# The first head group of an attention lead-in: transposed scores ahead of the next group's queries, two query copies moved to ScalarE, two weight splits moved back

## The chip, the cores and the metric

The kernel is one decoder block (attention, a routed feed-forward layer, a mixture of experts) and runs on the 8 cores of one Trainium2 chip, launched once. Each core handles one half of the tokens of one of four sequences, and the cores do not exchange anything. The metric is device microseconds of the slowest core; the median of the kernel before is 95.21 us over 3 runs (95.20 to 95.22). TensorE (PE in the profile) multiplies matrices, VectorE (DVE), ScalarE (ACT) and GpSimd (POOL) work elementwise, SyncE (SP) starts transfers. Each engine executes its own list of instructions in the order in which it is written, and waits on semaphores where an instruction needs another engine's result.

## The reference, cut to what matters

Three residual layers follow each other. The change lies in the first, a causal attention with 16 query heads, 4 key/value heads and two softmaxes per head:

```python
q = (x @ Wq).reshape(B, T, 16, 32)        # T = 256; x is the layer norm of the input
k, v = ...                                # 4 heads; each serves 4 query heads
q1, q2 = rope(q[..., :16]), rope(q[..., 16:])
k1, k2 = rope(k[..., :16]), rope(k[..., 16:])
a1 = softmax(q1 @ k1.T * scale + causal_mask)
a2 = softmax(q2 @ k2.T * scale + causal_mask)
out = (a1 - lam * a2) @ v                 # lam from four small vectors
out = groupnorm(out) * (1 - LAMBDA_INIT) @ Wo
x = x + out
x = x + expert_of_token(layernorm(x), ctx)            # 4 experts, chosen by the token id
x = x + moe(layernorm(x)) + shared_ffn(layernorm(x))  # 8 experts, top 2, and one shared, with biases
```

The third layer's weights are used as a high and a low part (the split of each weight piece: a rounded copy, and what the copy left out).

## The kernel before, in words

There are four head groups `g` (NG = 4); each has one key/value head and its four query heads. There are two token tiles `t` of 128 tokens. For one group the work is:

1. `queries(g, t)` (TensorE, four 128x128 matmuls, L1146): turns the split queries in `stack_q` so that the head dimension lies on the partitions, into a bank of PSUM; a copy to `qt` follows on ScalarE (`queries`, L556) for t = 0, or on VectorE (`queries`, L816) for those bank uses that the table `QUERIES_DVE` names.
2. `scores(g, i)`, i = 0 to 5 (TensorE, a mask matmul L1170 and one or two score matmuls L1173): plain scores, two of the first token tile, four of the second. `maxima(g, i)` (VectorE, L827) takes the negated row maxima of each.
3. `shift(g, t)` (GpSimd, L420 and L422) writes these maxima, split in two parts, into spare columns of `stack_q`. `shifted(g, t)` (TensorE, L1146 again) turns the queries a second time, now with their maxima in them; ScalarE copies them to `qt` (`shifted`, L570).
4. `scores_t(g, i, l)` (TensorE, L1188): six transposed score products a group, already less the maximum. ScalarE takes their exponential (`exps`, L581) into `probs`; GpSimd clears the masked halves (`past`, L448).
5. `outputs(g)` (TensorE, L1197 to L1220) sums and weighs them one group later; `invert` and `normalise` (VectorE) finish.

The queries of groups 1, 2 and 3 have to be made first: `projection` (TensorE, L1119), `later_products(j)` (VectorE, L774 and L775), `rotated(j)` (GpSimd, L412), `later_high(j)` (ScalarE, L532) and `later_low(j)` (VectorE, L780), for j = 2, 3, 4 in this order. `queries(1, t)`, `queries(2, t)` and `queries(3, t)` on TensorE wait for `later_low` of j = 2, 3 and 4.

Transposed queries and transposed scores share three banks of PSUM in a ring (`ring_use`, `query_use` give each its number). TensorE may write use k only once use k - 3 has been read:

```python
if k >= len(B_RING):
    pe.wait_ge(*taken(k - len(B_RING)))
```

and a transposed score product also waits for the copy of its shifted queries:

```python
pe.wait_ge(*taken(k - len(B_RING)))
pe.wait_ge(*taken(ring_use(g, (TR_0, TR_1)[t])))
```

The order on every engine is written out by hand: the calls at the end of each engine's block set it (L595 to L621 on ScalarE, L891 to L939 on VectorE, L451 to L484 on GpSimd, L1253 to L1317 on TensorE). Into this order are laid the splits of the third layer's weights: ScalarE makes the high part (`high_piece`, L587; `sgu_hi` is the first), GpSimd the low part (`low`, L307). The biases of the shared layer are split in the same way (`bias_rows`, L609 on ScalarE, L483 on GpSimd). In the list of the kernel, `low` on VectorE (L780) is the low part of the queries, which is another function than `low` on GpSimd.

Of the kernel before, what the change touches and what calls it, by code (L numbers as in the profile page):

```python
# [27 lines left out]
P = 128  # L28
# [3 lines left out]
REP = H // KV  # L32
# [33 lines left out]
def build(nc, a, out):  # L66
    ctx = ExitStack()
    with ctx:
# [172 lines left out]
        QUERIES_DVE = (1, 3, 13, 23)  # L241

        def ring_use(g, i):
            return 4 + 10 * min(g, 2) + 8 * max(g - 2, 0) + i

        def query_use(g, t):
            return 2 * g + t if g < 2 else ring_use(g - 2, QUERY + t)
# [94 lines left out]
        def _(pool):  # L342
# [117 lines left out]
            for g in range(NG):  # L460
# [8 lines left out]
                for i in ((0,), (1,), (2,), ())[g]:  # L469
                    low(i)  # L470
# [9 lines left out]
                if g == 0:  # L480

# [36 lines left out]
        def _(act):  # L518
# [34 lines left out]
            def queries(g, k):  # L553

                act.wait_ge(a_tr, k + 1)
                act.activation(qt[:, REP * g:REP * (g + 1), 0:P], ring_bank(k).rearrange("p (h s) -> p h s", h=REP), ACT.Copy  # L556
                               ).then_inc(a_taken, 1)
# [37 lines left out]
            queries(0, query_use(0, 0))  # L595
            keys(1)
            act.wait_ge(lam_sum, 1)
# [3 lines left out]
            queries(1, query_use(1, 0))  # L601
            for g in range(NG):
                shifted(g, 0)
                exps(g, 0)
                shifted(g, 1)
                if g == 0:

                    act.wait_ge(s_bias, 32)
                    act.activation(bias_rows[:, :], bias_in[:, 0, :], ACT.Copy).then_inc(b_bias_hi, 1)  # L609
                if g == 0:  # L610
                    later_high(3)
                    act.wait_ge(s_sgu, 16)
# [3 lines left out]
                for i in (range(0, 1), range(1, 3), range(3, 5), range(0))[g]:  # L616
                    high_piece(i)
                exps(g, 1)
                exps(g, 2)
                if g + 2 < NG:  # L620
                    queries(g + 2, query_use(g + 2, 0))  # L621
# [92 lines left out]
        def _(dve):  # L714
# [187 lines left out]
            queries(0)  # L902
            dve.wait_ge(lam_exp, 1)
            mark(dve.tensor_tensor(lam[:, 4:5], lam[:, 3:4], lam[:, 2:3], ALU.subtract))
            later_low(2)
            settle()
            dve.tensor_scalar(lam[:, 5:6], lam[:, 4:5], -LAMBDA_INIT, None, ALU.add).then_inc(lam_ready, 1)
            maxima(0, 2)
            maxima(0, 3)
            queries(1)  # L910
# [3 lines left out]
            for g in range(NG):  # L914
# [5 lines left out]
                if g < NG - 2:  # L920
                    later_low(3 + g)
# [9 lines left out]
                if g + 1 < NG:  # L931
                    for i in range(3, S_USES):
                        maxima(g + 1, i)
                if g + 2 < NG:
# [158 lines left out]
        def _(pe):  # L1093
# [171 lines left out]
            pe.wait_ge(s_w3, 16)  # L1265
            projection(0, 2)
# [282 lines left out]
```

## Time and profile before

| | us |
|---|---|
| median of 3 runs | 95.21 |
| the profiled execution, its own time | 95.11 |
| its span, from the first to the last instruction (slowest core) | 93.4 |
| spans of the other cores | 92.8 to 93.2 |
| TensorE busy in the span | 85.0 (91%) |
| VectorE, GpSimd, ScalarE busy | 68.3, 59.7, 48.2 |

About 1.7 us of the profiled execution's time lie outside the span. The granted clock of TensorE is 1.000 on seven cores and 0.999 on one. In the profile a matmul's end is modelled, so that a busy engine may also be one that waits a little inside the modelled end; the start of an instruction is the surer number. A group "x4" may join several instructions of one form; a matmul in full 32-bit precision stands as two records, so a projection of two instructions is an "x4".

### The profile page before, as it was taken

How to read it: one execution, taken by the hardware profiler on the slowest of the kernel's cores; microseconds unless marked ns; L12 is line 12 of the kernel's file. 1: busy time of each engine (PE TensorE's matmuls, PEld its weight loads, DVE VectorE, ACT ScalarE, POOL GpSimd, SP SyncE). 2: the span in 40 equal slices, each digit the busy share in tenths (PEclk: the TensorE clock that was granted, in tenths of full speed). 3: DMA queues.
4: the chain of work that ended last, by engine and by line, in shares of the span. 5: the costliest groups of instructions: out<-in, count | busy, mean ns of one | idle time of the engine just before them, and what ended most of it. 6: DMA issues, size and time to landing. Idle time of an engine off the chain costs nothing.

```text
span 93.4 us, 1753 instructions; the slowest of 8 cores (92.8 to 93.4 us)
## 1 busy us (share of the span) xinstructions
PE 85.0 (91%) x606; PEld 61.1 (65%) x606; DVE 68.3 (73%) x175; ACT 48.2 (52%) x99; POOL 59.7 (64%) x97
## 2 busy tenths in 40 slices
PE   3998799699779999999999999989899999999970
PEld 1447588477439558945464456759685879999950
DVE  5935886999898589969976999697634586856510
ACT  0503388024996989593766905442590753563300
POOL 5990695403999998799596564559993799700000
DMA  2979999999994000000000000000000000000001
GB/s 30 295 195 289 323 320 312 331 323 322 334 350 155 1 0 0 0 7 4 0 7 0 0 0 0 0 0 7 0 0 0 0 0 4 0 7 0 0 0 56
DMA packets 5393, 8.58 MB, mean 92 GB/s; under 512 B 548, under 2 KB 4229, under 8 KB 5384
## 3 DMA queue, kind: packets, MB, share of 16 engines
q1 hardware_dynamic: 4808, 8.06, 27.0%
q10 hardware_dynamic: 576, 0.41, 1.6%
q8 instruction: 5, 0.08, 0.3%
q14 instruction: 4, 0.03, 0.1%
HBM read 8.33 MB, written 0.13 MB: 91 GB/s over the span
## 4 chain that ended last, share of the span: by engine, by line
PE 78%; DVE 10%; ACT 6%; issue 2%; POOL 1%; DVEq 0%
PE bank L1146 8%; PE bank L1097 7%; PE bank L1188 6%; PE bank L1390 6%; PE bank L1391 5%; PE bank L1173 4%; PE bank L1217 4%; PE bank L1342 4%; PE bank L1351 4%; PE bank L1119 3%; PE bank L1170 3%; PE bank L1197 3%; PE bank L1396 3%; PE bank L1332 2%; PE bank L1220 2%; PE bank L1110 2%
## 5 line engine op out<-in xcount | busy, mean ns | idle before, releaser
L827 DVE TENSOR_REDUCE nmax<-bank 128x2 f32<-128x512 f32 (+1 forms) x24 | 15.3, 679 | 1.5 <-PE bank L1173 1.5
L581 ACT ACTIVATE probs<-bank 128x512 f32<-128x512 f32 x24 | 13.0, 593 | 6.2 <-PE bank L1188 6.2
L307 POOL TENSOR_TENSOR gu_lo<-gu,gu_hi 128x704 fp32r<-128x704 f32 x8 | 13.3, 1681 | 0.5 <-DVE y L966 0.5
L1173 PE MATMUL bank<-kt,qt 128*128 128x256 f32 (+1 forms) x32 | 11.6, 426 | 0.0
L1188 PE MATMUL bank<-qt,kt 128*128 128x512 f32 x24 | 10.1, 459 | 1.0 <-ACT probs L581 0.5
L1097 PE MATMUL bank<-filler 128*128 128x512 bf16 x26 | 8.6, 456 | 1.5 <-DVE filler L731 1.5
L1146 PEld LDWEIGHTS bank<-ident_r,stack_q 128*128 128x128 f32 x64 | 8.5, 190 | 1.8 <-issue 0.6
L1146 PE MATMUL bank<-ident_r,stack_q 128*128 128x128 f32 x64 | 9.1, 275 | 0.3 <-DVE stack_q L780 0.2
L1170 PE MATMUL bank<-mask,ident_b 128*128 128x256 bf16 (+1 forms) x24 | 7.6, 317 | 0.7 <-DVE qt L816 0.7
L448 POOL TENSOR_SCALAR_AFFINE_SELECT probs<-probs 128x512 f32<-128x512 f32 x12 | 7.4, 640 | 0.0
L685 ACT ACTIVATE gate_t<-bank,half_b 128x176 f32<-128x176 f32 (+1 forms) x9 | 3.8, 425 | 6.0 <-PE bank L1396 5.8
L1119 PE MATMUL bank<-w_pairs,xt 128*128 128x256 f32 x24 | 6.3, 390 | 0.6 <-DVE xt L750 0.6
L420 POOL TENSOR_SCALAR stack_q<-nmax 128x8 fp32r<-128x8 f32 x8 | 1.9, 239 | 7.5 <-DVE nmax L827 7.5
L307 POOL TENSOR_TENSOR dn_lo<-dn,dn_hi 128x1024 fp32r<-128x1024 f32 (+1 forms) x3 | 6.5, 2205 | 0.0
L1173 PEld LDWEIGHTS bank<-kt,qt 128*128 128x128 f32 x32 | 6.3, 197 | 0.3
L587 ACT ACTIVATE gu_hi<-gu 128x704 fp32r<-128x704 f32 x8 | 6.2, 789 | 0.0
L1188 PEld LDWEIGHTS bank<-qt,kt 128*128 128x128 f32 x24 | 4.4, 191 | 2.6 <-ACT probs L581 0.8
L1097 PEld LDWEIGHTS bank<-filler 128*128 128x128 bf16 x26 | 2.8, 117 | 4.4 <-issue 2.0
L570 ACT ACTIVATE qt<-bank 128x512 fp32r<-128x512 f32 x8 | 4.8, 604 | 1.6 <-PE bank L1146 1.6
L1390 PE MATMUL bank<-gu_hi,xnt 128*128 128x352 f32 x16 | 5.6, 347 | 0.0
L1027 DVE SCALAR_TENSOR_TENSOR gate_a<-gate_t,bank 128x176 f32<-128x176 f32 (+1 forms) x9 | 3.2, 357 | 3.0 <-ACT gate_t L685 2.9
L1119 PEld LDWEIGHTS bank<-w_pairs,xt 128*128 128x128 f32 x24 | 4.2, 190 | 1.7 <-DMA w_pairs<-dram_w_pairs 1.3
(196 smaller groups left out, 219.7 us busy)
## 6 DMA issues: line engine op xcount, KB each, us to landing
gu<-dram_gu SPq DMA_DIRECT2D x4, 704.0 KB, 14.5
dn<-dram_dn SPq DMA_DIRECT2D x1, 1664.0 KB, 19.2
ct<-dram_ctx SPq DMA_DIRECT2D x1, 1024.0 KB, 10.9
sgu<-dram_sgu SPq DMA_DIRECT2D x1, 712.0 KB, 11.1
w_pairs<-dram_w_pairs SPq DMA_DIRECT2D x2, 256.0 KB, 5.5
wo<-dram_wo SPq DMA_DIRECT2D x1, 512.0 KB, 8.4
xt<-dram_xt SPq DMA_DIRECT2D x1, 256.0 KB, 3.0
w_pairs<-dram_w_pairs ACTq DMA_DIRECT2D x1, 256.0 KB, 5.2
```

Of the source, the lines that this page charges most:

```text
L307: return engine.tensor_tensor(lo, w, hi.bitcast(F32), ALU.subtract)
L448: pool.affine_select(block, block, [[0, REP], [1, P]], ALU.is_ge, 0.0, base=0, channel_multiplier=-1).then_inc(a_kept, 1)
L581: act.activation(prob(g, s, t, l), ring_bank(k).rearrange("p (h s) -> p h s", h=REP), ACT.Exp, scale=DH ** -0.5).then_inc(a_taken, 1)
L587: act.activation(hi, w, ACT.Copy).then_inc(w_hi, 1)
L827: dve.tensor_reduce(out, score_bank(g, i).rearrange("p (m s) -> p m s", m=n), AX_X, ALU.max, negate=True).then_inc(a_max, 1)
L1097: pe.matmul(bank[:, b, :], filler[:, 0:P], filler[:, :], start=True, stop=True)
L1119: last = pe.matmul(dst, xt[:, c, t * P:(t + 1) * P], w_pairs[:, k, c, :], start=c == 0, stop=c == ND - 1)
L1146: last = pe.matmul(ring_bank(k)[:, h * P:(h + 1) * P], stack_q[:, t, REP * g + h, :, :, :].rearrange("p l v d -> p (l v d)"), ident_r[:, : ...
L1170: pe.matmul(diagonal, ident_b[:, :], mask[:, :].unsqueeze(1).to_broadcast([P, 2 * len(heads), P]), start=True, stop=False, skip_group_chec ...
L1173: last = pe.matmul(o[:, j, :, :], qt[:, REP * g + h, t * P:(t + 1) * P], kt[:, :, g, 0:n], start=False, stop=True, skip_group_check=True)
L1188: pe.matmul(o, kt[:, l, g, s * P:(s + 1) * P], qt[:, REP * g:REP * (g + 1), t * P:(t + 1) * P], start=not masked, stop=True, skip_group_ch ...
L1390: pe.matmul(o, lhs, rhs[0], start=start, stop=False, skip_group_check=True)
```

## The change

On TensorE, group 0 goes on at once: its scores come before the third pair of projections, `shifted(0, 0)` comes between its scores, and its first two transposed scores come ahead of `queries(1, 0)` and `queries(1, 1)`. Then come `shifted(0, 1)` and the rest of group 0's transposed scores among the scores of group 1. The ring numbers of group 0 follow the new order. From group 1 on, TensorE's order is as before.

ScalarE takes over the copies of `queries(0, 1)` and `queries(1, 1)`, which VectorE made before. `later_high(3)` goes from before `exps(0, 1)` to behind it. The first weight split (`sgu_hi`) and the split of the biases leave their place between `shifted(0, 1)` and `exps(0, 1)` and now come behind the copy of `queries(2, 0)`.

On VectorE `later_low(2)` goes behind `maxima(0, 3)`, and `later_low(3)` from before `maxima(1, 3)` to behind `maxima(1, 5)`. On GpSimd the low part of the first weight piece goes behind `past(0, 2)`.

ScalarE, from the copy of the first shifted queries of group 0 (`shifted(0, 0)`, which writes `qt`) to that of group 1. `probs` are the exponentials, `qt` the copied queries, `stack_q` is `later_high(3)`. Before:

```order
L570 ACTIVATE qt<-bank 128x4x128
L581 ACTIVATE probs<-bank 128x4x128 x2
L570 ACTIVATE qt<-bank 128x4x128
L609 ACTIVATE bias_rows<-bias_in 3x704
L532 ACTIVATE stack_q<-qk,rstd_a 128x16x16 x2
L587 ACTIVATE sgu_hi<-sgu 128x712
L581 ACTIVATE probs<-bank 128x4x128 x4
L556 ACTIVATE qt<-bank 128x4x128
L570 ACTIVATE qt<-bank 128x4x128
```

and now (L560 is `queries`, L574 `shifted`):

```order
L574 ACTIVATE qt<-bank 128x4x128
L585 ACTIVATE probs<-bank 128x4x128 x2
L560 ACTIVATE qt<-bank 128x4x128 x2
L574 ACTIVATE qt<-bank 128x4x128
L585 ACTIVATE probs<-bank 128x4x128 x2
L535 ACTIVATE stack_q<-qk,rstd_a 128x16x16 x2
L585 ACTIVATE probs<-bank 128x4x128 x2
L560 ACTIVATE qt<-bank 128x4x128
L591 ACTIVATE sgu_hi<-sgu 128x712
L629 ACTIVATE bias_rows<-bias_in 3x704
L574 ACTIVATE qt<-bank 128x4x128
```

`sgu_hi` and `bias_rows` now stand between the copy of `queries(2, 0)` and that of `shifted(1, 0)`, and two copies for group 1 stand behind the first two exponentials.

VectorE, from the first maxima of group 1 to the copy of `queries(2, 1)` (`nmax` are the maxima, `rope` is `later_products(4)`, `stack_q` is `later_low(3)`). Before:

```order
L827 TENSOR_REDUCE nmax<-bank 128x4 x2
L827 TENSOR_REDUCE nmax<-bank 128x2
L774 TENSOR_TENSOR rope<-bank,table 128x2x128
L775 TENSOR_TENSOR rope<-bank,table 128x2x128
L780 SCALAR_TENSOR_TENSOR stack_q<-qk,rstd_a,stack_q 128x8x16 x2
L827 TENSOR_REDUCE nmax<-bank 128x2 x3
L816 CAST qt<-bank 128x4x128
```

and now:

```order
L835 TENSOR_REDUCE nmax<-bank 128x4 x2
L835 TENSOR_REDUCE nmax<-bank 128x2
L782 TENSOR_TENSOR rope<-bank,table 128x2x128
L783 TENSOR_TENSOR rope<-bank,table 128x2x128
L835 TENSOR_REDUCE nmax<-bank 128x2 x3
L788 SCALAR_TENSOR_TENSOR stack_q<-qk,rstd_a,stack_q 128x8x16 x2
L824 CAST qt<-bank 128x4x128
```

`later_low(3)` and the three last maxima of group 1 have changed places.

The diff, cut to its core:

```diff
-        QUERIES_DVE = (1, 3, 13, 23)
+        QUERIES_DVE = (13, 23)
         def ring_use(g, i):
+            if g == 0:
+                return i + (2 if i < TR_1 else 4)
             return 4 + 10 * min(g, 2) + 8 * max(g - 2, 0) + i
         def query_use(g, t):
-            return 2 * g + t if g < 2 else ring_use(g - 2, QUERY + t)
+            return 5 * g + t if g < 2 else ring_use(g - 2, QUERY + t)
...
# GpSimd, loop over g
-                for i in ((0,), (1,), (2,), ())[g]:
-                    low(i)
+                if 0 < g < NG - 1:
+                    low(g)
...
                 if g == 0:
+                    low(0)
                     pool.wait_ge(b_bias_hi, 1)
...
# ScalarE
-            queries(0, query_use(0, 0))
+            queries(0, 0)
             keys(1)
+            queries(0, 1)
...
             later_high(2)
-            queries(1, query_use(1, 0))
             for g in range(NG):
                 shifted(g, 0)
                 exps(g, 0)
+                if g == 0:
+                    for t in range(NT):
+                        queries(1, t)
                 shifted(g, 1)
-                if g == 0:
-                    act.wait_ge(s_bias, 32)
-                    act.activation(bias_rows[:, :], bias_in[:, 0, :], ACT.Copy).then_inc(b_bias_hi, 1)
-                if g == 0:
-                    later_high(3)
-                    act.wait_ge(s_sgu, 16)
...
-                for i in (range(0, 1), range(1, 3), range(3, 5), range(0))[g]:
+                for i in (range(0), range(1, 3), range(3, 5), range(0))[g]:
                     high_piece(i)
                 exps(g, 1)
+                if g == 0:
+                    later_high(3)
                 exps(g, 2)
                 if g + 2 < NG:
-                    queries(g + 2, query_use(g + 2, 0))
+                    queries(g + 2, 0)
+                if g == 0:
+                    act.wait_ge(s_sgu, 16)
+                    high_piece(0)
+                    act.wait_ge(s_bias, 32)
+                    act.activation(bias_rows[:, :], bias_in[:, 0, :], ACT.Copy).then_inc(b_bias_hi, 1)
...
# VectorE
             maxima(0, 1)
-            queries(0)
...
+            maxima(0, 2)
+            maxima(0, 3)
             later_low(2)
...
-            maxima(0, 2)
-            maxima(0, 3)
-            queries(1)
             maxima(0, 4)
...
-                if g < NG - 2:
-                    later_low(3 + g)
+                if g == 1:
+                    later_low(4)
...
                     for i in range(3, S_USES):
                         maxima(g + 1, i)
+                if g == 0:
+                    later_low(3)
                 if g + 2 < NG:
                     queries(g + 2)
...
# TensorE
-            pe.wait_ge(s_w3, 16)
-            projection(0, 2)
             pe.wait_ge(a_kt0, 1)
             pe.wait_ge(a_kt1, 1)
             scores(0, 0)
             scores(0, 1)
-            projection(1, 2).then_inc(a_proj, 1)
             pe.wait_ge(a_kt0, NT)
             pe.wait_ge(a_kt1, NT)
             scores(0, 2)
+            pe.wait_ge(s_w3, 16)
+            projection(0, 2)
             scores(0, 3)
-            queries(1, 0)
-            queries(1, 1)
+            shifted(0, 0)
             scores(0, 4)
+            projection(1, 2).then_inc(a_proj, 1)
             scores(0, 5)
-            for g in range(NG - 1):
+            for l in range(2):
+                scores_t(0, 0, l)
+            for t in range(NT):
+                queries(1, t)
+            shifted(0, 1)
+            scores(1, 0)
+            scores(1, 1)
+            scores_t(0, 1, 0)
+            scores(1, 2)
+            scores_t(0, 1, 1)
+            scores_t(0, 2, 0)
+            scores(1, 3)
+            scores_t(0, 2, 1)
+            scores(1, 4)
+            scores(1, 5)
+            for t in range(NT):
+                queries(2, t)
+            for g in range(1, NG - 1):
                 shifted(g, 0)
...
```

## Rows read from the trace of the kernel before

**Rows 1.** Windows: busy us by engine, granted clock, DMA share, GB/s.

```profile
29.00:37.60 8.60, 8.60 (x86) 6.01 (x85) 7.04 (x13) 7.20 (x13) 7.83 (x12) 1.00 0.04 13
```

**Rows 2.** Timeline of TensorE: start, us, engine, line, what, idle before it.

```profile
14.66 1.08 PE L1119 MATMUL bank<-w_pairs,xt 128*128 128x256 f32 x4
15.57 0.38 PE L1170 MATMUL bank<-mask,ident_b 128*128 128x512 bf16 x1
...
16.49 1.03 PE L1119 MATMUL bank<-w_pairs,xt 128*128 128x256 f32 x4
18.25 0.27 PE L1170 MATMUL bank<-mask,ident_b 128*128 128x256 bf16 x1 [0.74 <-DVE qt L816]
...
18.60 0.28 PE L1170 MATMUL bank<-mask,ident_b 128*128 128x256 bf16 x1
...
24.52 0.47 PE L1188 MATMUL bank<-qt,kt 128*128 128x512 f32 x1 [0.49 <-ACT qt L570]
...
27.62 1.59 PE L1146 MATMUL bank<-ident_r,stack_q 128*128 128x128 f32 x12
...
29.98 0.70 PE L1188 MATMUL bank<-qt,kt 128*128 128x512 f32 x2
```

**Rows 3.** Timeline of ScalarE, same columns.

```profile
23.78 0.60 ACT L570 ACTIVATE qt<-bank 128x512 fp32r<-128x512 f32 x1
24.25 0.78 ACT L609 ACTIVATE bias_rows<-bias_in 3x704 fp32r<-3x704 f32 x1
...
25.73 0.78 ACT L587 ACTIVATE sgu_hi<-sgu 128x712 fp32r<-128x712 f32 x1
26.42 2.00 ACT L581 ACTIVATE probs<-bank 128x512 f32<-128x512 f32 x4
28.33 0.57 ACT L556 ACTIVATE qt<-bank 128x512 fp32r<-128x512 f32 x1
29.24 0.60 ACT L570 ACTIVATE qt<-bank 128x512 fp32r<-128x512 f32 x1 [0.34 <-PE bank L1146]
30.49 1.09 ACT L581 ACTIVATE probs<-bank 128x512 f32<-128x512 f32 x2 [0.65 <-PE bank L1188]
```

**Rows 4.** Timeline of VectorE, same columns.

```profile
14.80 0.69 DVE L809 CAST kt<-bank 64x512 fp32r<-64x512 f32 x1
16.22 1.29 DVE L827 TENSOR_REDUCE nmax<-bank 128x4 f32<-128x512 f32 x2 [0.72 <-PE bank L1173]
...
22.91 1.87 DVE L827 TENSOR_REDUCE nmax<-bank 128x4 f32<-128x512 f32 x3
24.70 0.41 DVE L774 TENSOR_TENSOR rope<-bank,table 128x256 f32<-128x256 f32 x1
...
25.86 1.09 DVE L780 SCALAR_TENSOR_TENSOR stack_q<-qk,rstd_a,stack_q 128x128 fp32r<-128x128 f32 x2 [0.41 <-ACT stack_q L532]
```

**Rows 5.** `later_low(4)`, from the same timeline.

```profile
32.89 0.62 DVE L780 SCALAR_TENSOR_TENSOR stack_q<-qk,rstd_a,stack_q 128x128 fp32r<-128x128 f32 x2 [0.72 <-ACT stack_q L532]
```

**Rows 6.** Timeline of GpSimd, same columns.

```profile
17.60 0.25 POOL L420 TENSOR_SCALAR stack_q<-nmax 128x8 fp32r<-128x8 f32 x1 [2.02 <-DVE nmax L827]
17.93 0.21 POOL L422 TENSOR_TENSOR stack_q<-nmax,stack_q 128x8 fp32r<-128x8 f32 x1
...
24.75 1.23 POOL L448 TENSOR_SCALAR_AFFINE_SELECT probs<-probs 128x512 f32<-128x512 f32 x2
25.95 0.85 POOL L412 TENSOR_TENSOR qk<-rope 128x256 f32<-128x256 f32 x1
26.76 1.09 POOL L405 TENSOR_TENSOR half_routed<-routed,const 128x512 f32<-128x512 f32 x1
...
32.83 0.23 POOL L420 TENSOR_SCALAR stack_q<-nmax 128x8 fp32r<-128x8 f32 x1
```

**Rows 7.** TensorE's first filler products, at the start of its timeline.

```profile
1.51 3.60 PE L1097 MATMUL bank<-filler 128*128 128x512 bf16 x8 [1.51 <-DVE filler L731]
```

**Rows 8.** The same fillers late, from the chain of waits: start, us, what.

```profile
55.73 1.53 PE bank L1097 x7
```

More of the change, by code:

```diff
@@ L551, in keys, with queries @@
                                bank[0:64, KT_BANK[t], :].rearrange("p (g s) -> p g s", g=KV), ACT.Copy).then_inc(a_kt0, 1)
-            def queries(g, k):
+            def queries(g, t):
+                k = query_use(g, t)
                 act.wait_ge(a_tr, k + 1)
-                act.activation(qt[:, REP * g:REP * (g + 1), 0:P], ring_bank(k).rearrange("p (h s) -> p h s", h=REP), ACT.Copy
+                act.activation(qt[:, REP * g:REP * (g + 1), t * P:(t + 1) * P], ring_bank(k).rearrange("p (h s) -> p h s", h=REP), ACT.Copy
                                ).then_inc(a_taken, 1)
@@ L1274, in _ @@
             scores(0, 2)
+            pe.wait_ge(s_w3, 16)
+            projection(0, 2)
             scores(0, 3)
-            queries(1, 0)
-            queries(1, 1)
+            shifted(0, 0)
             scores(0, 4)
+            projection(1, 2).then_inc(a_proj, 1)
             scores(0, 5)
-            for g in range(NG - 1):
+            for l in range(2):
[16 more added lines that the diff above has]
+            for g in range(1, NG - 1):
                 shifted(g, 0)
-                if g + 1 < NG:
-                    scores(g + 1, 0)
-                    scores(g + 1, 1)
+                scores(g + 1, 0)
+                scores(g + 1, 1)
                 for l in range(2):
@@ L1287, in _ @@
                 shifted(g, 1)
-                if g + 1 < NG:
-                    scores(g + 1, 2)
-                if g > 0:
-                    outputs(g - 1)
+                scores(g + 1, 2)
+                outputs(g - 1)
                 scores_t(g, 1, 0)
-                if g + 1 < NG:
-                    scores(g + 1, 3)
+                scores(g + 1, 3)
                 scores_t(g, 1, 1)
-                if g + 1 < NG:
-                    scores(g + 1, 4)
+                scores(g + 1, 4)
                 scores_t(g, 2, 0)
-                if g + 1 < NG:
-                    scores(g + 1, 5)
+                scores(g + 1, 5)
                 scores_t(g, 2, 1)
```

## The prediction

> **What bounds the kernel now.** I read the table of cores first (no core's clock stands out), then the windows by stage, the chain of waits, and last the timelines of the four engines from 14 to 33 us. In the stretch from 29 to 37.6 us TensorE is busy for 8.60 of 8.60 us [rows 1], so from there on group after group follows TensorE without a gap, and whatever delays the start of this stream delays the end by as much. Ahead of it TensorE waits: 0.74 us for VectorE's copy of queries (at 18.25) [rows 2], 0.49 us for a ScalarE copy (at 24.52) [rows 2], and more before 27.62, where `queries(2, 0)` starts. The change works on this lead-in. I therefore follow one number: when TensorE starts `scores_t(1, 0, 0)`, the first product of the stream that needs the shifted queries of group 1. Before, that is 29.98 [rows 2]. It starts 0.14 us after ScalarE's copy of these queries ends (29.24 + 0.60 = 29.84) [rows 3], the same 0.14 as at 24.52 behind a copy that ends at 23.78 + 0.60 = 24.38. So this copy has no slack before.
>
> **The lead-in gets earlier.** `scores(0, 0)` moves from behind a projection to its front: from 15.57 to 14.66 [rows 2], a gain of 0.91. VectorE can't use all of it: its copy of the second key tile lasts until 15.49, so the first maxima start at about 15.45, two take 1.29, and end at 16.74 in place of 17.51 [rows 4]. GpSimd answers 0.09 later and needs 0.54 (17.60 to 18.14) [rows 6], so `shifted(0, 0)` can start at 17.43. TensorE's own work: two scores 0.92 (15.57 to 16.49), one score of the second tile 0.35 (18.25 to 18.60), projection 0.91, a score 0.35; it reaches `shifted(0, 0)` at 17.2 and waits for GpSimd. Then this, 0.53 (a third of the 1.59 for twelve), a score, a projection and a score (0.35 + 0.91 + 0.35): `scores_t(0, 0, 0)` starts at 19.57 [rows 2].
>
> From there the path goes through ScalarE, which has two exponentials and the two copies it took over. An exponential starts 0.51 after its product (29.98 to 30.49), two take 1.09, and the next instruction starts 0.1 before their end (26.42 + 2.00 against 28.33) [rows 2, 3]: the copy of `queries(1, 0)` runs from 21.07 to 21.67. `scores(1, 0)` starts 0.14 later, at 21.81, and the first maxima of group 1 start 0.65 after that (15.57 to 16.22) [rows 2, 4], at 22.46. Before it was 22.91 [rows 4]: of the 0.91 some 0.45 is left. `later_low(2)` and the remaining VectorE and GpSimd work of group 0 end before this; by the same durations the shift of the second tile is ready at about 21.1, while TensorE, which takes instructions in their order, reaches `shifted(0, 1)` at 21.1 to 21.2.
>
> **VectorE then gives it back.** Before, three maxima, two products and `later_low(3)` lead to `queries(2, 0)`; now three more maxima stand ahead of `later_low(3)`. Three maxima and their hand-over are 1.79 (22.91 to 24.70), two products 0.7 (0.41 each, overlapping) [rows 4]: 22.46 + 1.79 + 0.7 + 1.79 = 26.74. `later_low(3)` has two prices in the trace: 0.62 [rows 5] and 1.09 [rows 4]. In the dear one GpSimd ran an addition of two tensors beside it, 25.95 to 26.80, and VectorE was done 0.15 after that (26.95); beside the cheap one GpSimd ran one of its small shifts (at 32.83) [rows 6]. Now GpSimd's `shift(1, 0)` starts at 23.84 (22.46 + 1.29 + 0.09), takes 0.54, then `past` 1.23, an addition 0.73 to 0.85 and `half_routed` 1.09 [rows 6]: it multiplies two tensors from about 26.4 to 27.5, just where `later_low(3)` starts. So the end of `later_low(3)` lies between 27.36 (not held) and 27.9 (held to 27.65, and its second half of some 0.3 after that). `queries(2, 0)` starts 0.06 later, between 27.42 and 27.96, against 27.62 before. I take 27.8, near the held end, as the row with the larger GpSimd instruction is the nearer one.
>
> Here the Trainium skill bears on the choice: GPSIMD Engine Reference, Key points, says that GpSimd shares its interfaces to SBUF with VectorE and contends with VectorE instructions that have two SBUF inputs; `later_low` has two. The row of 1.09 agrees; that of 0.62, beside a small GpSimd instruction, shows none of it. By the rule the end is 27.9, without it 27.36.
>
> **ScalarE adds the rest.** From the start of `queries(2, 0)` its copy starts 0.71 later (27.62 to 28.33) [rows 2, 3]. Before, ScalarE then idled 0.34 and took the shifted queries at 29.24. Now `sgu_hi` and the biases stand between. A copy hands on after 0.47 (23.78 to 24.25), `sgu_hi` after 0.69 (25.73 to 26.42), the biases, which last as long (0.78), after about 0.68, the copy of the shifted queries takes 0.60 and TensorE answers 0.14 later [rows 2, 3]: 0.71 + 0.47 + 0.69 + 0.68 + 0.60 + 0.14 = 3.29, where it was 2.36 (27.62 to 29.98). Before, both pieces stood ahead of the exponentials for which TensorE waited ahead of 27.62. That wait goes, but `later_low(3)` is late in its place.
>
> **Sum.** `scores_t(1, 0, 0)` starts between 27.42 + 3.29 = 30.71 and 31.25, against 29.98: 0.73 to 1.27 later. I take 1.0, a little under the 27.8 chosen above (+1.1), since several hand-overs of 0.04 to 0.14 are taken at their longest. TensorE's, VectorE's and GpSimd's work after that is the same; the low parts of the first weight piece and of the biases still end on GpSimd ahead of `shift(2, 0)`, and are needed only in the third layer. No transfer is moved. The profiled execution took 95.11, so 96.1; the runs' median is 0.10 above it, so I say 96.15.
>
> **Rivals.**
> - *The stream catches up: no change, or faster.* A matmul's end is modelled, so the 8.60 of 8.60 may hide waits of TensorE on VectorE. The last maxima of group 1 now end at about 26.8 and GpSimd's `past(0, 2)` follows earlier too. If 1.0 us of hidden waits goes within the next group, nothing is lost (95.1 to 95.4); if the stretch from `scores_t(1, 0, 0)` over 8.6 us shortens by 1.4, the kernel is faster, 94.8. It decides at 1.0. For it: the stretch begins with work that was ready early. Against: twelve matmuls of `queries` and `shifted` in 1.59 and the products behind them are TensorE's own work in every group, and VectorE can't run ahead of scores that start later.
> - *TensorE loses its clock.* From `scores(1, 0)` at 21.81 until 27.4 to 27.96 TensorE has two scores (0.92), four more (1.4) and four transposed products (at most 0.35 each, from 0.70 for two [rows 2]): 3.7 us of work, and then 1.9 to 2.4 us without any. The longest wait in this part of the trace before is the 0.74. The granted clock reads 1.00, yet at the very start, after 1.51 us of nothing, eight fillers took 3.60, 0.45 each [rows 7], and late ones 0.22 (1.53 for seven) [rows 8]: the levels of 1.2 and 2.4 GHz. If the idle time brings the slow level for as long as at the start, 1.8 us are added: 97.9. Against it: idle time alone did not show a return to the slow level anywhere in this trace after 7 us. The Trainium skill names the effect (TensorE: Matmul & The Clock Gate, HAM oscillation): an idle gap that is long enough throttles the engine again, and the next burst starts cold. No row here shows how long is enough.
> - *The lead-in keeps its whole 0.91.* If the maxima of group 1 start at 22.0 and `later_low(3)` isn't held, it ends at 26.9 and the product starts at 30.25, 0.27 late: 95.45. TensorE's own work up to 19.57 speaks against it.
>
> **How the numbers follow.** The forecast, 95.85 to 96.5, has 0.72; the kept lead-in 0.06; the lost clock 0.08; the stream that catches up 0.14, half of it within 0.2% (0.19 us, about what a measurement of this kernel tells from no change) and half faster. Faster 0.07, same 0.07, slower 0.86. A range of 8 in 10 has to take in the kept lead-in and a bit more than the held end: 95.4 to 96.7; the likeliest case's own is 95.85 to 96.5.
>
> **What would show it.** Right: first maxima of group 1 near 22.4; TensorE idle for about 2 us ahead of `queries(2, 0)`, released by VectorE's `stack_q`; that start at 27.4 to 28.0; a second wait of 0.8 us or so ahead of `scores_t(1, 0, 0)`, released by ScalarE's `qt`, with `sgu_hi` and `bias_rows` in front of that copy; everything after it about 1 us late. Wrong: `queries(2, 0)` before 26.9, no wait for that copy, or fillers and products at twice their length after the idle time.

## The result and the profile after

The changed kernel is slower, and by far more than was forecast: a median of 98.28 us over 10 runs (97.68 to 101.17) where the kernel before had 95.51 on the same chip, a ratio of 1.026 with an interval of 1.020 to 1.032. The forecast was 96.15, its range ended at 96.7. The kernel before is itself not steady here: most of its runs took 95.0 to 96.2, two took 98.0. The ratios and intervals in this document leave out disturbed executions, in which one die ran longer than the other at a lower clock (103.44 us once in `e8_free`, 103.64 once in `e10_splits_warm`) or the time was over 1.5% above the fastest, which is why this ratio is 1.026 although the medians give 1.029. The profiled execution of the changed kernel took 97.56 with a span of 95.8 us.

The table of cores, which showed nothing before, is the first view to read now (span, mean granted clock of TensorE):

```profile
core 1: 94.2 us, clock 1.000
core 2: 94.4 us, clock 1.000
core 3: 95.8 us, clock 0.964
core 4: 93.6 us, clock 1.000
...
core 6: 95.8 us, clock 0.964
```

Three cores ran at full clock throughout, five did not, and the two with the lowest clock are the two slowest. All five losses lie in one place: from 28 to 36 us the granted clock is 0.79 on cores 0, 5 and 7 and 0.57 on cores 3 and 6, and elsewhere from 8 us on it is 1.00 on every core. The page (core 6) shows where, in its row of the granted clock, one digit for each fortieth of the span, about 2.4 us:

```profile
PE   3979799999287999999999999998999999999980
...
PEclk9999999999995559999999999999999999999999
```

The windows of core 6 give it in microseconds; the column ahead of the DMA share is the granted clock, the number with its count behind the first comma TensorE's busy time:

```profile
28.00:29.00 1.00, 1.00 (x8) 0.88 (x8) 0.75 (x2) 1.00 (x3) 0.18 (x2) 0.93 0.81 260
29.00:31.00 2.00, 1.50 (x5) 1.09 (x4) 1.24 (x2) 1.05 (x3) 2.00 (x2) 0.50 0.14 50
...
33.00:35.00 2.00, 2.00 (x16) 0.59 (x12) 1.18 (x3) 1.78 (x4) 1.66 (x3) 0.50 0.00 0
35.00:36.00 1.00, 1.00 (x16) 0.50 (x12) 0.57 (x1) 0.00 (x0) 0.88 (x1) 0.66 0.00 0
36.00:38.00 2.00, 2.00 (x34) 1.22 (x23) 1.90 (x5) 0.65 (x2) 0.00 (x0) 1.00 0.00 0
...
29.00:37.60 8.60, 8.10 (x63) 4.44 (x61) 4.79 (x9) 4.99 (x10) 6.46 (x7) 0.61 0.03 12
```

The clock goes to the 1.2 GHz level shortly before 29 us and returns to 2.4 GHz between 35 and 36. From 33 to 35 us TensorE is busy for all of 2.00 us and gets 16 matmuls done. The last line is the stretch that the prediction started from: before, 86 matmuls at 1.00 [rows 1], now 63 at 0.61. What TensorE did before the fall stands in its timeline, core 6 first:

```profile
26.77 1.55 PE L1154 MATMUL bank<-ident_r,stack_q 128*128 128x128 f32 x12 [2.30 <-DVE stack_q L788]
...
28.70 0.85 PE L1181 MATMUL bank<-kt,qt 128*128 128x256 f32 x2
30.05 1.19 PE L1196 MATMUL bank<-qt,kt 128*128 128x512 f32 x2 [0.50 <-ACT qt L574]
...
38.93 1.58 PE L1154 MATMUL bank<-ident_r,stack_q 128*128 128x128 f32 x12
```

and the same instructions on core 4, whose clock stayed at 1.000:

```profile
27.14 1.55 PE L1154 MATMUL bank<-ident_r,stack_q 128*128 128x128 f32 x12 [2.31 <-DVE stack_q L788]
...
30.42 0.70 PE L1196 MATMUL bank<-qt,kt 128*128 128x512 f32 x2 [0.75 <-ACT qt L574]
...
36.64 1.58 PE L1154 MATMUL bank<-ident_r,stack_q 128*128 128x128 f32 x12
```

Both cores idle for 2.3 us ahead of `queries(2, 0)` and start it at full speed. On core 6 the clock falls about 2 us later; `scores_t(1, 0, 0)` then takes 1.19 in place of 0.70, and from its start to `queries(3, 0)` core 6 needs 8.88 us, core 4 6.22. Before it was 6.24, from 29.98 [rows 2] to this start:

```profile
36.22 1.57 PE L1146 MATMUL bank<-ident_r,stack_q 128*128 128x128 f32 x12
```

On a core that keeps its clock the stream is thus as long as before and starts later; on core 6, which loses it for over 6 us, 2.66 us come on top.

How much later it starts can be read against a point that the change leaves in place, VectorE's copy of the second key tile (cores do not start at one time, so distances are compared). Core 6, VectorE, then GpSimd's product beside `later_low(3)`, then ScalarE:

```profile
13.96 0.69 DVE L817 CAST kt<-bank 64x512 fp32r<-64x512 f32 x1
...
21.53 1.89 DVE L835 TENSOR_REDUCE nmax<-bank 128x4 f32<-128x512 f32 x3 [1.24 <-PE bank L1181]
...
25.80 0.92 DVE L788 SCALAR_TENSOR_TENSOR stack_q<-qk,rstd_a,stack_q 128x128 fp32r<-128x128 f32 x2
25.26 1.04 POOL L407 TENSOR_TENSOR half_routed<-routed,const 128x512 f32<-128x512 f32 x1
27.47 0.60 ACT L560 ACTIVATE qt<-bank 128x512 fp32r<-128x512 f32 x1 [2.14 <-PE bank L1154]
27.96 0.79 ACT L591 ACTIVATE sgu_hi<-sgu 128x712 fp32r<-128x712 f32 x1
28.65 0.77 ACT L629 ACTIVATE bias_rows<-bias_in 3x704 fp32r<-3x704 f32 x1
29.33 0.57 ACT L574 ACTIVATE qt<-bank 128x512 fp32r<-128x512 f32 x1
```

From the key copy to the first maxima of group 1 it was 22.91 - 14.80 = 8.11 [rows 4] and is 7.57: 0.54 gained. To `queries(2, 0)` it was 27.62 - 14.80 = 12.82 [rows 2, 4] and is 12.81: the gain is gone. From there to `scores_t(1, 0, 0)` it was 2.36 [rows 2] and is 3.28: 0.92 lost.

The span less the start of this key copy gives the same for the whole kernel, without what each core waited for its first weights:

| cores | us from the key copy to the end |
|---|---|
| before, all eight | 78.4 to 78.6 |
| changed, cores 1, 2 and 4 (clock 1.000) | 79.3 to 79.5 |
| changed, cores 0, 5 and 7 (0.982) | 79.9 |
| changed, cores 3 and 6 (0.964) | 81.8 |

So the later start costs 0.9 us, and the clock 0.5 on top on the cores that had it back after less than 4 us, but 2.5 on those that were without it for over 6 us.

The metric is the slowest of 8 cores. Over 13 executions of the changed kernel, 43 of 104 core records have a mean clock below 0.97 (another 24 lie between 0.97 and 0.99), and no execution is without one below 0.97. A mean does not say where the clock was lost; only the profiled execution shows the place.

### The profile page after: what moved, and what is told of

It is laid out like the page before. It is cut to its first block, busy times and chain, and to the rows that moved or that the text cites. A ratio compares the mean times of both kernels' runs of the same rounds, so it can differ in the third digit from the quotient of the medians.

```text
span 95.8 us, 1751 instructions; the slowest of 8 cores (93.6 to 95.8 us)
## 1 busy us (share of the span) xinstructions
PE 86.3 (90%) x604; PEld 62.3 (65%) x606; DVE 66.9 (70%) x173; ACT 49.5 (52%) x101; POOL 59.5 (62%) x97
## 4 chain that ended last, share of the span: by engine, by line
PE 74%; DVE 15%; ACT 4%; issue 3%; POOL 1%; DVEq 0%
PE bank L1154 7%; PE bank L1196 6%; PE bank L1105 6%; PE bank L1408 5%; DVE nmax L835 5%; PE bank L1225 5%; PE bank L1409 5%; PE bank L1360 4%; PE bank L1369 4%; PE bank L1181 3%; PE bank L1127 3%; PE bank L1205 3%; PE bank L1414 3%; PE bank L1228 2%; PE bank L1350 2%
## 5 line engine op out<-in xcount | busy, mean ns | idle before, releaser
L1181 PE MATMUL bank<-kt,qt 128*128 128x256 f32 (+1 forms) x32 | 12.2, 444 | 0.0
L1154 PEld LDWEIGHTS bank<-ident_r,stack_q 128*128 128x128 f32 x64 | 9.0, 199 | 4.1 <-DVE stack_q L788 2.6
L1105 PE MATMUL bank<-filler 128*128 128x512 bf16 x24 | 8.0, 461 | 1.6 <-DVE filler L739 1.5
L574 ACT ACTIVATE qt<-bank 128x512 fp32r<-128x512 f32 x8 | 4.8, 600 | 1.7 <-PE bank L1154 1.7
```

Of the source, the lines that this page charges most:

```text
L1105: pe.matmul(bank[:, b, :], filler[:, 0:P], filler[:, :], start=True, stop=True)
L1154: last = pe.matmul(ring_bank(k)[:, h * P:(h + 1) * P], stack_q[:, t, REP * g + h, :, :, :].rearrange("p l v d -> p (l v d)"), ident_r[:, : ...
L1181: last = pe.matmul(o[:, j, :, :], qt[:, REP * g + h, t * P:(t + 1) * P], kt[:, :, g, 0:n], start=False, stop=True, skip_group_check=True)
```

## The experiments

Two theories: **schedule and clock** (the stream starts 0.9 us late, and the wait of 2.3 us ahead of `queries(2, 0)` costs some core its clock, about 2 us more), against **schedule alone** (all of the loss is later starts, and the clock would have fallen without the change). Twelve kernels were run, on three chips; each ratio is to the kernel before on the same chip. On the first chip that kernel itself has a median of 97.69 us, since there some core had 0.982 or less in 12 of its 13 executions too; so the first four are read by their traces, core by core.

### e1_fill: work in the gap

```diff
             scores(1, 5)
+            pe.wait_ge(a_mul, 1)
+            pe.wait_ge(a_v, 1)
+            warm(SUM_BANK, 9)
             for t in range(NT):
                 queries(2, t)
```

> Nine filler products (about 2.0 us at 0.22 each) stand on TensorE between scores(1, 5) and queries(2, 0), where the changed kernel leaves it without work for 2.3 us. No wait and no other engine's order changes. Theory A (the idle gap makes cores lose TensorE's clock, and this is the part that the prediction missed): every core keeps a granted clock of 1.000, queries(2, 0) still starts when later_low(3) ends and scores_t(1, 0, 0) still waits 0.5 to 0.9 us for ScalarE; only the schedule's loss is left, 95.7 to 96.2 us. Theory B (the clock falls for another reason, or the loss lies in the schedule): clocks of 0.96 to 0.98 on several cores as in the changed kernel, 97.5 us or more.

Measured: 97.6 us (96.11 to 98.78, 4 runs). Core 2 of the profiled execution, TensorE's timeline and its window from 28 to 36 us:

```profile
27.59 1.55 PE L1154 MATMUL bank<-ident_r,stack_q 128*128 128x128 f32 x12 [0.36 <-DVE stack_q L788]
...
30.86 0.70 PE L1196 MATMUL bank<-qt,kt 128*128 128x512 f32 x2 [0.76 <-ACT qt L574]
```

```profile
28.00:36.00 8.00, 7.24 (x79) 4.91 (x77) 4.83 (x9) 6.65 (x12) 7.10 (x9) 1.00 0.24 76
```

All eight cores show 1.00 in that window. The schedule is still the late one (`queries(2, 0)` to `scores_t(1, 0, 0)` 3.27). The one execution in which every core stayed above 0.99 took 96.11, inside the 95.7 to 96.2 expected. In the others one or two cores have 0.982 or less; in the profiled one it is core 4, between 10 and 14 us, and where it was in the other two no trace shows. In the profiled execution, then, the stream starts as late as in the changed kernel, only the idle time is gone, and no core loses its clock at 28 us. The median says little, as losses at another place cover it; `e6` and `e7` below repeat the test without them.

### e2_splits and e3_low: one part undone each

`e2_splits` puts the weight splits back to their place before the change, `e3_low` puts `later_low(3)` back:

```diff
                 shifted(g, 1)
+                if g == 0:
+                    act.wait_ge(s_sgu, 16)
+                    high_piece(0)
+                    act.wait_ge(s_bias, 32)
+                    act.activation(bias_rows[:, :], ...)
```

> The changed kernel with sgu_hi and the bias split back on ScalarE between shifted(0, 1) and exps(0, 1), later_high(3) and later_low(3) left where the change put them. The wait for ScalarE's copy ahead of scores_t(1, 0, 0) should go (0.9 us), the gap ahead of queries(2, 0) stays at 1.9 to 2.3. Theory A (it is the first gap that costs the clock): several cores still below 1.000, 96.2 to 97.4 us; a core that keeps its clock ends 0.9 earlier than such a core of the changed kernel. Theory C (it takes the two gaps together to lose it): all clocks at 1.000 and 95.0 to 95.4 us.

```diff
-                if g == 1:
-                    later_low(4)
+                if g < NG - 2:
+                    later_low(3 + g)
...
-                if g == 0:
-                    later_low(3)
```

> The changed kernel with later_low(3) alone back ahead of maxima(1, 3) on VectorE; the two splits stay behind queries(2, 0) on ScalarE. later_low(3) then waits for later_high(3) and ends 1.3 to 1.4 us earlier: the gap ahead of queries(2, 0) falls from 2.3 to about 1.2, the wait of 0.5 to 0.9 ahead of scores_t(1, 0, 0) stays. Theory A: with the short gap every core keeps 1.000, and 94.6 to 95.0 us. Theory C (the second wait alone is enough to lose the clock): clocks still below 1.000, over 96 us.

Measured: 98.6 us (98.03 to 99.08), ratio 1.019 [1.004, 1.035], and 97.25 (97.23 to 97.28), ratio 1.010 [0.996, 1.024]. TensorE's timeline, core 2 of `e2_splits`, and the window 28 to 36 us of its core 0:

```profile
27.32 1.55 PE L1153 MATMUL bank<-ident_r,stack_q 128*128 128x128 f32 x12 [2.00 <-DVE stack_q L787]
...
29.68 0.68 PE L1195 MATMUL bank<-qt,kt 128*128 128x512 f32 x2
```

```profile
28.00:36.00 8.00, 8.00 (x75) 5.78 (x75) 4.98 (x9) 5.04 (x9) 7.21 (x9) 0.79 0.31 78
```

The second wait is gone (2.36 from the one to the other, as before the change), but a gap of 2.00 us stays, and six of the eight cores show 0.79 in that window: the first gap is enough, it does not take both. The two cores that kept 1.00 (2 and 6) need 78.4 and 78.5 us from the key copy to the end, as before the change. `e3_low`, core 2, then the early wait of its core 1 and what followed there:

```profile
26.59 1.55 PE L1152 MATMUL bank<-ident_r,stack_q 128*128 128x128 f32 x12 [1.09 <-DVE stack_q L788]
...
29.86 0.70 PE L1194 MATMUL bank<-qt,kt 128*128 128x512 f32 x2 [0.75 <-ACT qt L574]
```

```profile
7.78 2.07 PE L1125 MATMUL bank<-w_pairs,xt 128*128 128x256 f32 x4 [2.15 <-DMA w_pairs<-dram_w_pairs]
```

```profile
8.00:14.00 6.00, 6.00 (x19) 5.10 (x20) 2.39 (x10) 0.91 (x2) 2.20 (x5) 0.50 1.00 312
```

With a gap of 1.09 us all eight cores keep 1.00 from 28 to 36, so the second wait alone, 0.75 us, does not take the clock. Yet each of its executions has a core at 0.964, and the 94.6 to 95.0 us expected did not come; in the profiled one it is core 1, which waited 2.15 us for a transfer at the start and ran at 1.2 GHz until 14 us. It looks like the same loss at another place, behind another releaser. In the profiles of these three kernels an early wait of 1.91 or 2.15 us was followed by a loss both times; of the 14 cores with one of 1.0 to 1.7 us, one lost its clock (1.09 us, core 4 of `e1_fill`).

### e4_best: the lead-in kept, the rest undone

`later_low(3)` and `later_high(3)` go back to their places, `sgu_hi` and the split of the biases to ScalarE's free time ahead of the exponentials:

```diff
+            act.wait_ge(s_bias, 32)
+            act.activation(bias_rows[:, :], ...)
             for g in range(NG):
                 shifted(g, 0)
+                if g == 0:
+                    act.wait_ge(s_sgu, 16)
+                    high_piece(0)
                 exps(g, 0)
...
```

> The new order of group 0 on TensorE without the two moves that cost: later_low(3) back ahead of maxima(1, 3), later_high(3) back ahead of exps(0, 1), the bias split on ScalarE right behind later_high(2) and sgu_hi between the copy of shifted(0, 0) and exps(0, 0), where ScalarE waited 1.3 and 1.2 us. If the prediction's two terms are the schedule's loss and the rest is the clock, queries(2, 0) starts some 2 us earlier than before, scores_t(1, 0, 0) follows without a wait, all clocks stay at 1.000: 93.0 to 93.6 us. If the new order of group 0 is itself a loss: 95 us or more.

Measured: 96.65 us (94.92 to 97.51, 10 runs), ratio 0.993 [0.983, 1.002]; the three executions in which all cores kept their clock took 94.92, 95.07 and 95.28, so the 93.0 to 93.6 expected was missed even there. On core 2 `scores_t(1, 0, 0)` starts 1.24 us nearer to the key copy than before, but from the key copy to the end only 0.4 is left of that (78.1). VectorE's two `later_low` and what GpSimd ran beside them:

```profile
25.09 1.49 DVE L787 SCALAR_TENSOR_TENSOR stack_q<-qk,rstd_a,stack_q 128x128 fp32r<-128x128 f32 x2
...
31.87 2.04 DVE L787 SCALAR_TENSOR_TENSOR stack_q<-qk,rstd_a,stack_q 128x128 fp32r<-128x128 f32 x2 [0.72 <-ACT stack_q L535]
25.67 0.76 POOL L414 TENSOR_TENSOR qk<-rope 128x256 f32<-128x256 f32 x1
26.39 1.08 POOL L407 TENSOR_TENSOR half_routed<-routed,const 128x512 f32<-128x512 f32 x1
...
30.13 1.73 POOL L309 TENSOR_TENSOR sgu_lo<-sgu,sgu_hi 128x712 fp32r<-128x712 f32 x1
31.81 1.69 POOL L486 TENSOR_TENSOR bias_rows<-bias_rows,bias_in 3x704 fp32r<-3x704 f32 x1
```

The pair that takes 0.62 beside a small shift [rows 5] takes 1.49 (`later_low(3)`) and 2.04 (`later_low(4)`) beside these operations on two tensors. That this is what gives the gain back one group later is argued here; `e8_free` takes these operations away.

### e5 to e7: the clock held

`e5_before_warm` adds five fillers at the start to the kernel before, to hold the clock through the early waits; `e6_after_warm` adds them to the changed kernel, `e7_after_both` adds the nine of `e1_fill` as well.

```diff
             last.then_inc(a_mean, 1)
+            warm(7, 5)
```

> The kernel before, with five more filler products (1.1 us) on TensorE between the two products of the mean and the first projection, where it waits for the first pair of weights; in the last runs that wait was 0.6 to 2.2 us, and the cores in which it was long ran at a lower clock from 8 to 15 us. If these idle times cost the clock too: the clocks come to 0.996 or more on nearly every core, and the time falls to 95.2 to 95.7 us where the kernel before, on the same chip, has 97.7. If not: no change.

> The changed kernel with the same five early fillers; its gap of 2.3 us ahead of queries(2, 0) stays empty. Theory A: several cores still fall to 0.96 to 0.98, now between 28 and 36 us alone, and the time is 97.3 to 98.3. A core that keeps its clock spans 0.5 to 1.0 more than such a core of the kernel before.

> The changed kernel with both sets of fillers, five early and nine in the gap ahead of queries(2, 0). Theory A: no core loses its clock, and what is left against the kernel before with its early fillers is the schedule's loss alone, the sum of the prediction: 0.6 to 1.1 us slower, 95.9 to 96.5. Theory B (more is lost in the schedule than the sum says): over 97.

Measured, on a chip where the kernel before has 95.3:

| kernel | us, median (range) | ratio to before |
|---|---|---|
| e5_before_warm | 95.59 (95.22 to 95.66) | 1.003 [1.001, 1.006] |
| e6_after_warm | 98.4 (98.35 to 98.65) | 1.034 [1.031, 1.036] |
| e7_after_both | 96.5 (96.43 to 96.65) | 1.014 [1.012, 1.016] |

Every core of every execution of `e5_before_warm` has 1.000; of `e7_after_both` at least 0.996. Of `e6_after_warm` 15 of 32 core records lie below 0.97, some in each execution, and in the profiled one five cores lose the clock, all between 27 and 37 us; its time is 0.1 above the interval expected. The profiled execution of `e6_after_warm` (cores) and the timeline of `e7_after_both` (core 1):

```profile
core 1: 96.7 us, clock 0.962
...
core 5: 94.2 us, clock 1.000
```

```profile
25.59 2.12 PE L1105 MATMUL bank<-filler 128*128 128x512 bf16 x9
28.05 1.55 PE L1155 MATMUL bank<-ident_r,stack_q 128*128 128x128 f32 x12 [0.35 <-DVE stack_q L788]
...
31.33 0.70 PE L1197 MATMUL bank<-qt,kt 128*128 128x512 f32 x2 [0.75 <-ACT qt L574]
```

Nine products that nobody reads, in time that was idle, make the changed kernel 1.9 us faster (98.4 to 96.5): that is the clock. What is left against the kernel before under the same early fillers, 96.5 - 95.59 = 0.91 us, is the schedule; from the key copy to the end it is 79.3 to 79.5 against 78.4 to 78.6. Together they are the 2.8 us that `e6_after_warm` loses to `e5_before_warm`. Schedule alone falls.

### e10_splits_warm, e11_low_warm, e12_routes_warm: the parts of the 0.91

These three start from `e7_after_both`, so that the clock plays no part. The first two undo what `e2_splits` and `e3_low` undid. The third moves GpSimd's `half_routes` from beside `later_low(3)` to the last group. In the gap stand 8, 4 and 8 fillers:

```diff
                 if g == 0:
                     rotated(4)
-                    half_routes()
...
+                if g == NG - 1:
+                    half_routes()
                 if g > 0:
                     own_tokens(g - 1)
```

> The changed kernel with early fillers and fillers in the gap (e7_after_both, 96.5 us), with sgu_hi and the biases put back ahead of the exponentials of shifted(0, 1): the ScalarE term alone is taken out, with the clock at 1.00. Theory: queries(2, 0) starts at about 28.0 as there, the wait of 0.75 us ahead of scores_t(1, 0, 0) goes and the kernel needs 0.7 to 0.95 us less, 95.6 to 95.8, ratio near 1.006. Rival: the weight splits now hold back the exponentials ahead of queries(2, 0), so it starts later by their 1.6 us and nothing is gained: 96.5, ratio 1.014.

> The changed kernel with early fillers, with later_low(3) alone put back ahead of the last three maxima of group 1, and four fillers in the gap that is left: the VectorE term alone is taken out, with the clock at 1.00. Theory: queries(2, 0) starts 1.1 to 1.3 us earlier (the wait ahead of it was 1.09 without fillers, against 2.31), the wait ahead of scores_t(1, 0, 0) stays at 0.75, and the kernel needs 0.9 to 1.3 us less than e7_after_both: 95.2 to 95.6, ratio 1.000 to 1.005. Rival: GpSimd's work of group 1 is held back by later_low(3) as much as VectorE gains, the stream starts no earlier, 96.3 or more.

> e7_after_both with GpSimd's half_routed moved from beside later_low(3) to the last group, so that GpSimd runs no product of two tensors while VectorE computes later_low(3); eight fillers in the gap. Theory: later_low(3) takes 0.62 in place of 0.93, queries(2, 0) starts 0.3 earlier and the kernel needs 0.3 us less, 96.2, ratio near 1.011. Rival: the next GpSimd instruction, past(0, 2) or one of the shifts, holds it as half_routed did: later_low(3) at 0.9 and 96.5, ratio 1.014.

Measured, where the kernel before has 95.24: 95.48 us, ratio 1.003 [1.000, 1.006]; 95.24, ratio 0.998 [0.996, 1.002]; 96.1, ratio 1.008 [1.006, 1.010]. All profiles show clocks of 0.996 or more. TensorE on core 1 of the first two, then VectorE and GpSimd on core 1 of the third:

```profile
27.81 1.55 PE L1154 MATMUL bank<-ident_r,stack_q 128*128 128x128 f32 x12 [0.26 <-DVE stack_q L787]
...
30.17 0.68 PE L1196 MATMUL bank<-qt,kt 128*128 128x512 f32 x2
```

```profile
26.25 1.55 PE L1153 MATMUL bank<-ident_r,stack_q 128*128 128x128 f32 x12 [0.20 <-DVE stack_q L788]
...
29.52 0.70 PE L1195 MATMUL bank<-qt,kt 128*128 128x512 f32 x2 [0.75 <-ACT qt L574]
```

```profile
26.62 0.60 DVE L789 SCALAR_TENSOR_TENSOR stack_q<-qk,rstd_a,stack_q 128x128 fp32r<-128x128 f32 x2
26.78 0.27 POOL L422 TENSOR_SCALAR stack_q<-nmax 128x8 fp32r<-128x8 f32 x1 [0.65 <-DVE nmax L836]
```

Against the 96.5 of `e7_after_both`, the splits in their old place give back 1.0 us, and the distance from `queries(2, 0)` to `scores_t(1, 0, 0)` is 2.36 again: ScalarE's term, all of it. `later_low(3)` in its old place gives back 1.26, with the distance still 3.27: VectorE's order costs that much, and the lead-in's gain had hidden it. With this one move undone the changed order is even a little faster than the kernel before with its early fillers (95.24 against 95.59; 78.0 to 78.2 us from the key copy to the end, against 78.4 to 78.6). Without `half_routed` beside it `later_low(3)` takes 0.60 in place of 0.93, and 0.4 us come back. In each case the first theory's side of the expectation held; `e10_splits_warm` came out 0.12 us below the interval given for it, `e12_routes_warm` 0.1 below its number, `e11_low_warm` inside. The two chips differ by 0.06 us in the kernel before.

### e8_free and e9_free_cold: a version that is faster

`e8_free` is `e4_best` with the early fillers, and with GpSimd's tensor work out of the way: `rotated(4)` behind `past(0, 2)`, `half_routes` in the last group, the low part of the biases at the end. `e9_free_cold` is the same without the fillers.

> The fourth kernel of the last runs (new order of group 0, splits in ScalarE's old waits, later_low(3) and later_high(3) in their old places) with the early fillers, and GpSimd's additions taken away from beside later_low: rotated(4) goes behind past(0, 2), half_routed to the last group, the low part of the biases behind the low part of the sixth weight piece. In the run of the fourth kernel later_low(3) took 1.49 and later_low(4) 2.04 us beside such additions, and the 0.9 us that it was ahead at scores_t(1, 0, 0) were gone one group later. If GpSimd's additions hold VectorE: both take 0.6 to 0.7, queries(2, 0) starts about 0.8 earlier than in the fourth kernel, nothing is lost in group 1, and the spans fall from 93 to 91.3 to 91.8, the time to 93.2 to 93.8. If the length of later_low has another cause: spans of 93.

> e8_free without the five fillers at the start. In a run where TensorE keeps its clock through its first waits, this kernel should need what e8_free needed less the 0.3 us that the early fillers cost there (95.59 against 95.3 for the kernel before): about 93.6 us, ratio near 0.982. Where a core loses its clock at 7 to 15 us it should need about 1.9 us more, 95.5. Rival: the early fillers were what kept TensorE's clock between 25 and 36 us too; then this kernel shows a granted clock below 0.95 there on some cores and needs 95.5 or more.

Measured: 93.86 us, ratio 0.985 [0.983, 0.987], and 93.95 (93.53 to 94.37), ratio 0.987 [0.980, 0.994]: faster than both kernels. Core 2 of `e8_free`, TensorE and VectorE:

```profile
25.89 1.55 PE L1151 MATMUL bank<-ident_r,stack_q 128*128 128x128 f32 x12 [0.60 <-DVE stack_q L786]
28.24 0.68 PE L1193 MATMUL bank<-qt,kt 128*128 128x512 f32 x2
...
24.81 1.02 DVE L786 SCALAR_TENSOR_TENSOR stack_q<-qk,rstd_a,stack_q 128x128 fp32r<-128x128 f32 x2
```

The gap is 0.60 us, there is no second wait, and the granted clock from 28 to 36 us is 1.00 on all cores of both profiles, so the early fillers are not what keeps it there. From the key copy to the end the cores of `e8_free` need 76.8 to 77.1 us, 1.6 less than before. Two expectations missed in part: the median of `e8_free` is 0.06 above its interval, with the two `later_low` at 1.02 and 1.08 us and not 0.6 to 0.7, and a lost clock was expected to bring `e9_free_cold` to 95.5. The two executions of `e9_free_cold` in which every core stayed at 0.996 or above took 93.53 and 93.61, the two with a core at 0.982 took 94.30 and 94.37.

## Why the prediction was wrong

The step that failed is the term for the idle time ahead of `queries(2, 0)`. The prediction saw the gap (1.9 to 2.4 us without any work), but its sum put the gap's effect on TensorE's clock at nothing: it took the work behind the gap as "the same", at full speed. The loss of the clock stood only among the rivals, with a chance of 0.08. The runs show a gap of 2.3 us behind which five of eight cores fell to 1.2 GHz, in the middle of the stream, and 1.9 us of the kernel's time come back when the gap is filled (98.4 to 96.5).

- **Lead-in.** 0.45 left at the first maxima of group 1; measured 0.54. Right.
- **VectorE.** `queries(2, 0)` 0.18 late (27.8 against 27.62); measured 0.01 early. The order was right, and so was what holds `later_low(3)`. The hold was sized by the row of 1.09 (25.86 to 26.95) [rows 4], to 27.9; GpSimd's product came earlier and held only the first part: 0.92 in place of 0.62. The Trainium skill's rule (GPSIMD Engine Reference, Key points: contention with VectorE instructions that have two SBUF inputs) agrees with 0.60, 0.93 and 1.49 us for the two instructions of `later_low(3)` and 2.04 for those of `later_low(4)`, by what GpSimd ran beside them.
- **ScalarE.** 3.29 from `queries(2, 0)` to `scores_t(1, 0, 0)`; measured 3.28, and `e10_splits_warm` shows that the two splits are the cause. Right.
- **Sum of the schedule.** 1.0; measured 0.91 with the clock held, and 0.9 on the three undisturbed cores of the profile. The sum is right, its parts are so only in part: `queries(2, 0)` was put 0.18 late and ScalarE's wait at 0.93, measured -0.01 and 0.92.
- **The stream catches up** (0.14): 6.22 against 6.24 us from `scores_t(1, 0, 0)` to `queries(3, 0)` at full clock. It does not.
- **The clock.** The mechanism and the place (the gap, given as 1.9 to 2.4 us, measured 2.3) stood in the prediction; the chance did not follow from them. Two things made it small. "Idle time alone did not show a return to the slow level anywhere in this trace" was counted as evidence against, though the longest wait of TensorE in that part of the trace was 0.74 us and nothing there could have shown it; the kernel's own losses, in 2 of 8 executions of the kernel before on the second chip (97.64 and 97.72 among 95.09 to 95.33), were not in that one trace either. And the working never counts the cores, where the slowest of eight decides: with 43 of 104 core records hit, the chance that all eight escape, if they were independent, is an estimated (61/104)^8, about 0.014. The Trainium skill names the effect (TensorE: Matmul & The Clock Gate, HAM oscillation: an idle gap throttles the engine again and the next burst runs cold). The trace agrees as to the effect, with 0.50 granted from 29 to 35 us on core 6 behind a gap of 2.30; but the first 2.1 us of that burst still ran at full speed.
- **The clock's price.** 1.8; measured 1.9 between `e6` and `e7`. That the numbers meet is luck. The 1.8 supposed a slow stretch as long as at the start of the kernel, eight fillers in 3.60 us [rows 7]. The cores that were slow for about as long paid 0.5 us; the 1.9 comes from cores that were slow for longer (over 6 us; 2.5 each on cores 3 and 6 of the changed kernel, 1.9 and 2.3 on cores 1 and 4 of `e6`, counted from the key copy), and that one of the eight would be among these was not part of the working.

What stays open: why one core falls and another does not behind the same gap (2.30 and 2.31 us on cores 6 and 4), and why some have their clock back early and some late. In the runs it differs from core to core and from execution to execution.

## What to carry to other kernels

Before costing a reordering by who waits for whom, list TensorE's idle gaps after it: a gap far longer than any in the trace before can be a cost of its own, and on eight cores the chance that the slowest one pays it is close to 1 even where each core, by itself, pays it in four cases of ten. Where such a gap can't be closed, a few products that nobody reads, put into it, are the cheapest test and a fair remedy. And a wait that an earlier order hid (here GpSimd's operations on two tensors beside a VectorE instruction) can come back as soon as the two are moved beside each other.

## What the runs showed of the hardware

- Gaps of 2.00 and 2.3 us in TensorE's work cost six and five of eight cores their clock (`e2_splits`; the changed kernel and `e6_after_warm`); with 1.09 us (`e3_low`) and 0.36 us (`e1_fill`) at the same place no core of the profiled execution lost it.
- The fall need not come at the gap's end: in the changed kernel it came 0.7 to 2.1 us after `queries(2, 0)` had started at full speed, on one core of `e6_after_warm` 0.3 us before that start. The low level lasted less than 4 us on some cores and over 6 on others.
- On the first chip the clock also falls behind waits on the transfer of `w_pairs` at the start: both cores that waited 1.91 and 2.15 us lost it, and one of the 14 that waited 1.0 to 1.7. Five fillers there cost 0.3 us (95.59 against 95.3), and every execution of `e5_before_warm` kept its clock; the kernel before lost it there in two of eight executions only, so this run does not show what they save.
- Two VectorE instructions with two tensors each (`later_low`) take 0.60 to 2.04 us, depending on what GpSimd runs beside them. In `e8_free`, where GpSimd runs a selection over `probs` beside the first of them, they take 1.02.
